# First attention: the closing chain of an even batch in two other banks, its units alternating with the first seven score units of the odd batch

**Trace summary.** How to read it: one execution, slowest core, us unless ns; L and a number is a source line. 1 busy time by engine, 2 the same in 40 slices (tenths; PEclk the granted TensorE clock), 3 DMA queues, 4 the chain that set the end, 5 groups by cost and what they waited for, 6 DMA issues and landing times.

```text
span 1285.0 us, 17158 instructions
## 1 busy us (share of the span) xinstructions
PE 1109.4 (86%) x4696; PEld 536.2 (42%) x4696; DVE 740.8 (58%) x1759; ACT 515.7 (40%) x1069; POOL 31.7 (2%) x31
## 2 busy tenths in 40 slices
PE   3987989997989979977888769899878999899697
PEld 1223434443356634643322233444433665356342
DVE  4863856534777557656753168664339675485512
ACT  3264146552334315224454531656340433342243
POOL 1000000000000000000000001000001000000000
PEclk8698979999999999998999979999989999899899
DMA  3523000000010010004100140000001000100000
GB/s 115 167 92 114 2 1 2 2 2 1 0 67 1 2 66 1 1 17 135 56 20 2 41 164 2 2 2 2 1 1 43 25 1 1 66 1 1 11 1 8
DMA packets 18818, 39.73 MB, mean 31 GB/s; under 512 B 3430, under 2 KB 15462, under 8 KB 17110
## 3 DMA queue, kind: packets, MB, share of 16 engines
q1 hardware_dynamic: 18716, 38.51, 9.5%
HBM read 30.91 MB, written 7.59 MB: 30 GB/s over the span
## 4 chain that ended last, share of the span: by engine, by line
PE 68%; DVE 15%; issue 7%; ACT 6%; DMA 3%; DVEq 1%; SPq 0%; ACTq 0%
PE bank L564 62%; DVE m_tok L1286 3%; PE bank L569 3%; PE bank L751 2%; ACT probs_a L974 2%; DVE vals L1366 1%; DMA experts<-w_in 1%; DVE x_tok L1219 1%; DMA k_scr<-probs_a 1%; DVE tiles_b L1412 1%; DMA region<-k_scr 1%; DVE ln_st_a L1208 1%; DVE region L1485 0%; DVE tiles_b L1624 0%; DVE tiles_b L1338 0%
## 5 line engine op out<-in xcount | busy, mean ns | idle before, releaser
L564 PE MATMUL bank<-region 128*128 128x128 f32 (+3 forms) x1120 | 259.3, 338 | 61.0 <-ACT probs_a L974 22.4
L1286 DVE TENSOR_REDUCE m_tok<-bank 128x1 f32<-128x512 f32 x256 | 169.0, 685 | 109.5 <-PE bank L564 103.0
L974 ACT ACTIVATE probs_a<-bank 128x512 f32<-128x512 f32 x256 | 149.6, 596 | 201.2 <-PE bank L564 200.1
L564 PEld LDWEIGHTS bank<-region 128*128 128x128 f32 (+2 forms) x1120 | 125.6, 149 | 231.8 <-ACT probs_a L974 76.2
L1135 ACT ACTIVATE probs_b<-bank,b1c 128x512 f32<-128x512 f32 x128 | 87.9, 687 | 168.5 <-PE bank L564 168.5
L1412 DVE TENSOR_TENSOR tiles_b<-bank,tiles_b 128x512 f32<-128x512 f32 x128 | 88.1, 688 | 100.9 <-PE bank L564 99.0
L564 PE MATMUL bank<-x_chan,experts 128*128 128x512 f32 x256 | 137.0, 619 | 6.6 <-DMA region<-k_scr 6.6
L564 PE MATMUL bank<-probs_b,experts 128*128 128x512 f32 x256 | 136.6, 616 | 2.7 <-ACT tiles_b L1142 1.8
L564 PE MATMUL bank<-tiles_b,experts 128*128 128x512 f32 x256 | 135.8, 612 | 0.1
L564 PE MATMUL bank<-experts,x_chan 128*128 128x512 f32 x256 | 124.7, 614 | 2.2 <-DVE vals L1366 1.5
L1045 ACT ACTIVATE p_ring<-p_ring,f_negmax 128x128 f32<-128x128 f32 (+3 forms) x128 | 71.4, 558 | 87.8 <-DVE f_negmax L1385 86.7
(11 more groups left out here) (214 smaller groups left out, 1124.6 us busy)
## 6 DMA issues: line engine op xcount, KB each, us to landing
experts<-w_in SPq DMA_DIRECT2D x4, 2048.0 KB, 8.0
experts<-ve_in SPq DMA_DIRECT2D x2, 2048.0 KB, 9.6
experts<-oe_in SPq DMA_DIRECT2D x2, 2048.0 KB, 14.0
region<-q_scr SPq DMA_DIRECT2D x4, 864.0 KB
region<-k_scr SPq DMA_DIRECT2D x4, 864.0 KB
k_scr<-probs_a SPq DMA_DIRECT2D x6, 384.0 KB, 4.1
k_scr<-p_ring SPq DMA_DIRECT2D x6, 384.0 KB, 12.0
region<-q_scr SPq DMA_DIRECT2D x4, 288.0 KB
```

The source lines that it names most:

```text
L564: return pe.matmul(o, lhsT=l, rhs=r, start=start, stop=stop, skip_group_check=True)
L974: act.activation(probs_a[:, j % RING_A, :], bank[st_bank(first, j)[0]][:], ACT.Exp).then_inc(s["st_exp"], 1)
L1286: dve.tensor_reduce(m_tok[:, n:n + 1], bank[s_bank(batch, first, u, n)[0]][:], AX.X, ALU.max).then_inc(s["s_max"], 1)
```

**Old kernel.**

| what | value |
|---|---|
| time before | 1289.82 us, median of 3 (1286.89 to 1294.37) |
| profiled execution | 1286.74 us, span of the core 1285.0 us |
| TensorE (PE) busy | 1109.4 us, 86% |
| VectorE (DVE) busy | 740.8 us, 58% |
| ScalarE (ACT) busy | 515.7 us, 40% |
| chain that ended last, by engine | PE 68%, DVE 15%, issue 7%, ACT 6%, DMA 3% |
| the same by line | L564 (matmul helper) 62%, L1286 (row maximum) 3%, L569 (transpose helper) 3% |

**Computes.**

```
x = layernorm(x + L0_attn(x))   # 16 heads of 8; the change is at the end of this line
x = layernorm(x + L0_ffn(x))    # 8 heads of 64, causal, value and output experts picked by argmax
x = layernorm(x + L1_attn(x))   # gated linear attention scan
x = layernorm(x + L1_ffn(x))    # 8 experts, top 2

def L0_attn(x):
    q, k = rmsnorm(x @ Wq.T + bq), rmsnorm(x @ Wk.T + bk)   # per token
    v = x @ Wv.T + bv
    attn = softmax(q @ k.T * 8 ** -0.5)                     # per head, 512 x 512
    return (attn @ v) @ Wo.T + bo                           # Wo, bo and the layer norm: the closing chain
```

**Modification.** Units are moved and nothing is left out. The seven closing units leave the generator `l0` and become one of their own, `l0_end`. For an even batch it is run at the head of the loop body, one unit of it and then one of the odd batch's attention, seven times; then the odd batch's attention goes on beside the FFN as before. For the odd batch, `l0_end` is chained behind `l0`. The even chain uses banks A2 and B7 in place of A0 and A1. The wait of the odd attention for `l0_done` moves from its start to its first transposed score, and waits for the end of the even batch's maxima, exponentials and value products stand at its start. The table of the even stage loses its last seven entries, so its partner stages are paced against a shorter list.

```diff
-    l0=[...] + [0.99] * (GROUPS * SLOTS) + [1.01] * (2 + LN_UNITS),
+    l0=[...] + [0.99] * (GROUPS * SLOTS),
...
+    a_begun, b_begun = L0_END if over_a else 0, LN_UNITS if over_b else 0
+    for _ in range(a_begun):
+        next(over_a)
+        next(stage_a)
...
     alone("l0", l0((0, 0), first=True))
     with eng.Fori(0, pairs) as p:
-        tail = side_by_side("l0_odd", l0((p, 1)), "ffn", ffn((p, 0)), keep_tail=True)
+        odd = itertools.chain(l0((p, 1)), l0_end((p, 1)))
+        tail = side_by_side("l0_odd", odd, "ffn", ffn((p, 0)), over_a=l0_end((p, 0)), keep_tail=True)
...
+        def end_banks(par):
+            return (A0, A1) if par else (A2, B7)
...
             if stage == "l0":
-                if which == 1:
-                    eng.wait_ge(s["l0_done"], counter((pair, 0))("l0_done", 1))
...
 # TensorE, start of the odd attention
+                    pe.wait_ge(s["s_max"], before("s_max", H0 * T))
+                    pe.wait_ge(s["st_exp"], before("st_exp", H0 * T))
+                    pe.wait_ge(s["m_rows"], before("m_rows", GROUPS))
+                    pe.wait_ge(s["o_norm"], before("o_norm", GROUPS))
 # TensorE, first transposed score of the odd batch
+                        if i == 0 and g == 0 and par:
+                            pe.wait_ge(s["l0_done"], before("l0_done", 1))
 # TensorE, closing chain
+            def l0_end(batch):
+                at, par = counter(batch), batch[1] % 2
+                turned, projected = end_banks(par)
                 pe.wait_ge(s["o_norm"], at("o_norm", GROUPS))
-                turn_tiles(bank[A0], lambda t: heads_out[:, t, :]).then_inc(s["at_t"], 1)
+                turn_tiles(bank[turned], lambda t: heads_out[:, t, :]).then_inc(s["at_t"], 1)
                 yield
                 pe.wait_ge(s["at_sb"], at("at_sb", 1))
                 for t in range(T):
-                    last = mm(bank[A1][:, ...], tiles_a[:, 1, ...], w["wo0"][:])
+                    last = mm(bank[projected][:, ...], tiles_a[:, 1, ...], w["wo0"][:])
                 last.then_inc(s["attn_y"], 1)
                 yield
                 yield from waits(3)
                 pe.wait_ge(s["l0_out"], at("l0_out", 1))
-                turn_tiles(bank[A0], lambda t: x_tok[:, par, t, :]).then_inc(s["l0_turn"], 1)
+                turn_tiles(bank[turned], lambda t: x_tok[:, par, t, :]).then_inc(s["l0_turn"], 1)
```

More of the change, by code:

```diff
@@ L74 @@
     m_in3=16, st_out=H0 * T, st_exp=H0 * T, pv=H0 * T, o_sb=GROUPS, o_t=GROUPS, o_norm=GROUPS, at_t=1, at_sb=1,
-    attn_y=1, l0_var=1, l0_rs=2, l0_out=1, l0_turn=1, l0_done=1, l0_link=44,
+    attn_y=1, l0_var=1, l0_rs=2, l0_out=1, l0_turn=1, l0_done=1, l0_link=44, l0_end_link=1 + 2 * T,
     fp=len(PROJ), fp_sb=TAKEN[-1], gate_p=1, gate_e=1, gate_done=1, ve=T * EF, ve_first=T,
@@ L95 @@
 LN_UNITS = 5
+L0_END = 2 + LN_UNITS
 PRELUDE = 6
@@ L104 @@
 UNIT_TIMES = dict(
-    l0=[0.3] * (2 * PRELUDE) + [5.0] * 4 + [1.04] * LEAD + [0.99] * (GROUPS * SLOTS) + [1.01] * (2 + LN_UNITS),
-    l0_odd=[1.04] * LEAD + [0.99] * (GROUPS * SLOTS) + [1.01] * (2 + LN_UNITS),
+    l0=[0.3] * (2 * PRELUDE) + [5.0] * 4 + [1.04] * LEAD + [0.99] * (GROUPS * SLOTS),
+    l0_odd=[1.04] * LEAD + [0.99] * (GROUPS * SLOTS) + [1.01] * L0_END,
     ffn=[1] + [1.09] * (len(PROJ) + 1) + [0.86] * (T * EF) + [0.5] * 2 + [t for u in range(STEPS) for t in step_times(u)]
@@ L111, with unit_order @@
 )
-def unit_order(a, b, b_begun, b_kept):
+def unit_order(a, b, a_begun, b_begun, b_kept):
     order, at = [], dict(a=0.0, b=0.0)
-    left = dict(a=list(UNIT_TIMES[a]), b=list(UNIT_TIMES[b])[b_begun:len(UNIT_TIMES[b]) - b_kept])
+    left = dict(a=list(UNIT_TIMES[a])[a_begun:], b=list(UNIT_TIMES[b])[b_begun:len(UNIT_TIMES[b]) - b_kept])
     total = {n: sum(u) for n, u in left.items()}
@@ L130, in alone, with side_by_side, two_by_two @@
     assert units == len(UNIT_TIMES[name]), (name, units, len(UNIT_TIMES[name]))
[L133 to L138, removed]
+def side_by_side(name_a, stage_a, name_b, stage_b, over_a=None, over_b=None, keep_tail=False):
+    a_begun, b_begun = L0_END if over_a else 0, LN_UNITS if over_b else 0
+    for _ in range(a_begun):
+        next(over_a)
+        next(stage_a)
+    for _ in range(b_begun):
+        next(over_b)
         next(stage_b)
-    for turn in unit_order(name_a, name_b, begun, LN_UNITS if keep_tail else 0):
+    for turn in unit_order(name_a, name_b, a_begun, b_begun, LN_UNITS if keep_tail else 0):
         next(stage_a if turn == "a" else stage_b)
     over = [(name_a, stage_a)] if keep_tail else [(name_a, stage_a), (name_b, stage_b)]
-    for name, stage in over:
+    for name, stage in over + ([("l0", over_a)] if over_a else []):
         assert next(stage, None) is None, name
     return stage_b
-def two_by_two(eng, pairs, l0, ffn, gla, moe):
+def two_by_two(eng, pairs, l0, l0_end, ffn, gla, moe):
     alone("l0", l0((0, 0), first=True))
     with eng.Fori(0, pairs) as p:
-        tail = side_by_side("l0_odd", l0((p, 1)), "ffn", ffn((p, 0)), keep_tail=True)
-        tail = side_by_side("gla", gla((p, 0)), "ffn", ffn((p, 1)), tail, keep_tail=True)
-        side_by_side("gla", gla((p, 1)), "moe", moe((p, 0)), tail)
+        odd = itertools.chain(l0((p, 1)), l0_end((p, 1)))
+        tail = side_by_side("l0_odd", odd, "ffn", ffn((p, 0)), over_a=l0_end((p, 0)), keep_tail=True)
+        tail = side_by_side("gla", gla((p, 0)), "ffn", ffn((p, 1)), over_b=tail, keep_tail=True)
+        side_by_side("gla", gla((p, 1)), "moe", moe((p, 0)), over_b=tail)
         with eng.If(p < pairs - 1):
@@ L396, in l0 @@
                     fill_keys(1, *others)
-                yield from waits(2 + LN_UNITS)
+            def l0_end(batch):
+                yield from waits(L0_END)
             def ffn(batch):
@@ L437, in moe @@
                 yield
-            two_by_two(sp, B // 2, l0, ffn, gla, moe)
+            two_by_two(sp, B // 2, l0, l0_end, ffn, gla, moe)
         def proj_bank(i):
@@ L484, in class_a_free @@
             if stage == "l0":
-                if which == 1:
-                    eng.wait_ge(s["l0_done"], counter((pair, 0))("l0_done", 1))
-                elif which == 2:
+                if which == 2:
                     eng.wait_ge(s["gla_done"], counter((pair, 1))("gla_done", 1))
@@ L531, in l0, with l0_end @@
                 pool.tensor_tensor(x_tok[:, par], x_tok[:, par], w["bo_row"][:].unsqueeze(1).to_broadcast([P, T, P]), ALU.add).then_inc(s["xb"], 1)
-                for _ in range(len(UNIT_TIMES["l0_odd" if par else "l0"])):
-                    yield
+                yield from waits(len(UNIT_TIMES["l0_odd"]) - L0_END if par else len(UNIT_TIMES["l0"]))
+            def l0_end(batch):
+                yield from waits(L0_END)
             def ffn(batch):
@@ L553, in moe @@
                 yield from waits(len(UNIT_TIMES["moe"]))
-            two_by_two(pool, B // 2, l0, ffn, gla, moe)
+            two_by_two(pool, B // 2, l0, l0_end, ffn, gla, moe)
         @block.tensor
@@ L610, in l0 @@
                 else:
+                    before = counter((batch[0], batch[1] - 1))
                     pe.wait_ge(s["stack_a"], at("stack_a", 16 * 3))
+                    pe.wait_ge(s["s_max"], before("s_max", H0 * T))
+                    pe.wait_ge(s["st_exp"], before("st_exp", H0 * T))
+                    pe.wait_ge(s["m_rows"], before("m_rows", GROUPS))
+                    pe.wait_ge(s["o_norm"], before("o_norm", GROUPS))
                 for u in range(LEAD + GROUPS * SLOTS):
@@ L672, in l0 @@
                 for t in range(T):
-                    last = mm(bank[A1][:, t * P:(t + 1) * P], tiles_a[:, 1, t * P:(t + 1) * P], w["wo0"][:])
+                    last = mm(bank[projected][:, t * P:(t + 1) * P], tiles_a[:, 1, t * P:(t + 1) * P], w["wo0"][:])
                 last.then_inc(s["attn_y"], 1)
@@ L921, in moe @@
                 yield from waits(LN_UNITS)
-            two_by_two(pe, B // 2, l0, ffn, gla, moe)
+            two_by_two(pe, B // 2, l0, l0_end, ffn, gla, moe)
         @block.scalar
@@ L981, in l0, with l0_end @@
                     act.wait_ge(loaded, all_loaded)
+            def l0_end(batch):
+                at, par = counter(batch), batch[1] % 2
+                turned, _ = end_banks(par)
                 act.wait_ge(s["at_t"], at("at_t", 1))
-                act.activation(tiles_a[:, 1, :], bank[A0][:], ACT.Copy).then_inc(s["at_sb"], 1)
+                act.activation(tiles_a[:, 1, :], bank[turned][:], ACT.Copy).then_inc(s["at_sb"], 1)
                 yield
@@ L990, in l0 @@
                 act.wait_ge(s["l0_turn"], at("l0_turn", 1))
-                act.activation(x_chan[:, par], bank[A0][:], ACT.Copy).then_inc(s["l0_done"], 1)
+                act.activation(x_chan[:, par], bank[turned][:], ACT.Copy).then_inc(s["l0_done"], 1)
                 yield
@@ L1167, in moe @@
                 yield from waits(3)
-            two_by_two(act, B // 2, l0, ffn, gla, moe)
+            two_by_two(act, B // 2, l0, l0_end, ffn, gla, moe)
```

(11 more changed lines are left out.)

**Predicted.** TensorE was taken to bound the start of odd attention and FFN, at a clock of 0.73. From 1289.8 us, 3 us came off for the first pass and 0.5 for the second: about 1286.3 us, range 1281 to 1293.

**Outcome.** The kernel now needs 0.75% more time.

Over 20 runs each, the changed kernel takes 1297.80 us at the median (1294.53 to 1317.66) and the kernel before 1289.57 us (1285.01 to 1300.08). The ratio is 1.0075, with a 95% interval of 1.0051 to 1.0098. The ratios come from all fast runs of both kernels and are not the quotients of the two medians; the one run at 1317.66 us was a slow one. The profiled execution took 1300.3 us, with a span of 1298.5 us.

What follows compares the result with a forecast made beforehand.

Steps and rivals of the forecast that it cites:

- Failed step 1: Closing chains of the even batches: two maxima ahead of chain steps cost 0.9 us in the first, 1 us in the second.
- Failed step 2: Odd attention beside the FFN: seven scores taken out shorten the stage by 2.5 us in each pass.
- Failed step 3: Start of odd attention and FFN, first pass: 11 us at clock 0.73 lose 3 us; the fuller chain gives 1.5 back.
- The place of the second chain: Behind the 5.62 us gap at the pass's head: serial, 8 us plus 1; the stretch before shrinks by about 7 us.
- The way to slower that was named: Experts' stretch before the gap: delayed transposed scores leave 2 us of shrinkage, no clock gain; about 1293 us, low clock 1297.
- The first pass in the trace: First even batch's chain and the odd stage after it: filling the chain with seven scores makes the pass 3 us shorter.

**Why the prediction was wrong.**

**The outcome and its main cause.** The forecast was 1286.3 us (1281 to 1293), a gain of 3.5 us. The kernel took 1297.80 us against 1289.57 us, a ratio of 1.0075 (1.0051 to 1.0098). The main cause is the alternation of the chain with the odd batch's scores. With the chain at the same new place and in the same new banks, but by itself, the kernel took 1290.24 us; with the seven odd scores among it, 1297.55 us beside it on the same chip. That is 7.3 us for an edit that was to gain time twice. The price seems to go with the place: with the even batches' chains moved ahead of the jump back (and ahead of the loop) the ratio to the kernel before was 1.0083 with the scores and 1.0028 without, but with the second chain and its scores beside the experts' tail, where that chain stood before, it was 1.0012 (0.9967 to 1.0056), an interval that still overlaps that of the changed kernel. Slower by over 0.5% had been given a chance of 0.08.

**Failed step 1: "two maxima will stand ahead of steps of the chain, which costs 0.9".** The right mechanism was seen and sized too small: 0.9 us in the first chain, and 1 us on top of the bare chain in the second. In the traces each chain pays about 2 us. The first takes 10.44 us from its first transposes to the FFN's gate (the FFN's first matmul), where it took 8.53 us before and 8.42 us with the chain alone in the new banks. The second takes 12.04 and 11.85 us in two profiles of the changed kernel, and 9.78 and 9.79 us when alone. Three waits make it up in the second chain: 0.95 us ahead of the residual sum, 0.47 us ahead of the normalization, and 0.84 us from there to the gate. The last was not in the sum at all: the eighth score waits for a maximum of 0.69 us on VectorE, and the gate stands behind that score in TensorE's program, though its input `x_chan` is complete (in the first chain at 121.00 us, with the gate at 121.97). The Trainium skill, "TensorE: Matmul & The Clock Gate", section "Architectural detail: the array is 16× 32×32, not 1× 128×128", states that ScalarE and VectorE are "strict FIFO". The trace agrees: VectorE ran two maxima from 116.92 us on and began the normalization at 118.09 us, although its factors had been ready since 117.57 us.

**Failed step 2: the seven scores that leave the FFN stage were to give back 2.5 us in each pass.** They gave back nothing that adds up. The first odd stage (the odd attention beside the FFN, from gate to gate) took 189.55 and 189.59 us in the two profiles of the changed kernel, and 192.51 and 187.03 us with the chain alone, which has seven more units in it: the mean differs by 0.2 us. The second odd stage, the same in the loop's second pass, took 191.75 and 191.15 us against 187.60 and 187.40 us, so it was 3.9 us longer with less work. VectorE was busy only 113.7 of 187.4 us there with the chain alone, so its maxima don't pace this stage; TensorE was busy 172.9 us.

**Failed step 3: "the fuller chain may hold some of the clock", 1.5 us back.** The clock behind the chain did not rise. In the first chain the granted clock was 0.84, more than the 0.75 and 0.71 of the chain alone in the new banks, but less than the 0.90 before. Over the 11 us from the gate on it was 0.69 in both profiles of the changed kernel and 0.77 before. The second chain ran at 0.50, the lower of the two levels (1.2 of 2.4 GHz), from end to end in the first profile, as it did alone. Length times missing clock gives an estimate of 7.7 us of lost clock for the second odd stage of the changed kernel (191.75 us at 0.96) and 1.9 us for that of the chain alone (187.60 us at 0.99), which is more than the difference of that stage. Much of it lies 50 to 70 us behind the gate: two stretches of 10 us at 0.81 and 0.84 in the first profile of the changed kernel and at 0.67 and 0.82 in the second, and at 1.00 in both profiles of the chain alone. Why the clock falls there was not isolated. It doesn't come with the scores among the chain at every place: ahead of the jump and beside the experts' tail this stage had 0.98 and took 189.29 and 188.64 us.

**What the sum of 7.3 us is made of.** About 4.2 us are shown directly as the longer way to the two gates. The rest, some 3 us, is a balance. The second odd stage was 3.9 us longer, and the stretch of attention beside the experts, which leads up to the second pass, took 164.8 and 164.6 us in place of 163.0 and 163.7 us, with the same instructions in the same order. Against that, what lies behind the second odd stage was 2.3 us shorter in the mean (344.75 and 345.90 us against 348.76 and 346.57 us). These stages differ by the granted clock, so this part is a reading of two profiles each and not a separate experiment.

**The place of the second chain: its cost was sized about right, its return was not.** The forecast was that moving the second chain behind the gap, the 5.6 us at the head of the pass in which TensorE stands still, costs 9 us and shortens the stretch ahead of it by 7 us. The chain alone took 9.8 us there, and the changed kernel's head 12.04 us in place of 0.39 us. The stretch beside the experts fell from 167.1 us to 163.0 and 163.7 us, so it gave 3 to 4 us and not 7 (2.3 and 2.6 us in the changed kernel). VectorE now runs the attention's last step where it ran the chain (at 740.87 us, against 734.02 us before), and the experts' sum still comes right behind it, at 741.08 us, against 741.01 us before. By these profiles the place should cost 5 to 6 us up to the gate. The times don't show that much: alone at the head the kernel had ratios of 1.0021 (0.9979 to 1.0063) and 0.9987 (0.9963 to 1.0011) in two sets of runs. The second set, timed more closely, leaves room from 4.8 us less to 1.4 us more for the place; where the profiles' 5 to 6 us are made up stays open. That the whole loss came from this place, the first theory after the result, fell with these runs.

**The way to slower that was named,** tighter expert matmuls that delay the transposed scores and a low clock through the second chain, up to 1297 us, hit the time but not the cause. The stretch did shrink by only 2.3 us (167.14 to 164.82), as that sentence had it, and the second chain ran at 0.50 throughout in the first profile, but the kernel with the chain alone has the same tighter packing and the same low clock there, and no loss of this size.

**The first pass in the trace** would have been read as 0.3 us of gain (1.9 us more in the chain, 2.2 us less in the stage). That gain is within what one program shows between profiles: the first odd stage of the chain alone took 192.51 us once and 187.03 us once, on two chips, at a granted clock of 0.95 and 0.98. Among its twelve runs on one chip the fastest took 1286.23 us at a mean clock of 0.953 and the longest 1302.86 us at 0.932. The Trainium skill says in "TensorE: Matmul & The Clock Gate", section "What's actually happening", that the number of matmuls at the low clock varies from run to run of one kernel with the clock gate's phase at its start. The two profiles agree in so far as the clock of one program varies, with 5.5 us in this stage; what sets it is not shown.

**What to carry to other kernels.**

Where work that fills the idle time of a latency-bound chain runs, as here, in program order on the chain's own engines, each piece has to be short against the slack of the step behind it. Here one or two maxima of 0.69 us ahead of VectorE's steps, and a filler matmul with a wait ahead of the chain's successor, made an 8.4 us chain 2 us longer. Filling such a chain on engines that it doesn't need next, or putting the filler behind the step that the chain waits for, might avoid this; neither was tried here. Credit the fill with nothing until the stage it was taken from is known to get shorter. And time the kernel with the chain moved but not filled beside the one with both, before a loss is put down to the place.

**What the runs showed of the hardware that was not expected.**

The gap at the head of the second pass goes with the jump back. In every profile TensorE waited there for nothing that the profile shows: 5.13 to 6.34 us in the six profiles with the experts' tail ahead of the jump, 7.75 and 8.54 us in the two with the chain there. Where the loop is entered for the first time there is no such gap: with the chain alone ahead of the loop, `x_chan` was complete at 119.43 us and the gate followed at 119.57 us. Why the gap is longer behind the chain is not shown. While other engines still finish the experts' tail, part of it is covered: in the changed kernel VectorE worked until 748.20 us, and TensorE went on at 749.96. With a chain that has to end first, it is not (ratio 1.0028 alone ahead of the jump, 0.9987 alone behind it).

The granted clock in a stage of some 190 us differed with a reordering that lay ahead of it, 0.96 with the scores among the chain and 0.99 without, in two profiles of each order; the fall to 0.67 to 0.84 came some 50 us into the stage. In the other pass it differed between two profiles of one order (0.95 and 0.98). One profile can't price a change of 2 or 3 us in such a stage.
